# One scratch tensor for the split keys of two attention layers, written in two parts

**Trace summary.** The page is one execution under the profiler, slowest core; times in us unless marked ns, Lnnn a source line. Parts: engine busy times, 40 slices in busy tenths (PEclk is TensorE's granted clock), DMA queues, the critical chain, the costliest instruction groups (busy, mean ns, idle before and its releaser), DMA issues.

```text
span 658.4 us, 10821 instructions
## 1 busy us (share of the span) xinstructions
PE 568.1 (86%) x3536; PEld 450.4 (68%) x3536; DVE 464.4 (71%) x1168; ACT 436.2 (66%) x828; POOL 238.2 (36%) x499
## 2 busy tenths in 40 slices
PE   2430788799989999999999999999999999999896
PEld 1220566677777777778787777777777878767685
DVE  4360388579686868687786978686868788886464
ACT  3220565577678677868676767767786868679872
POOL 4520054445052524334352515151433344252130
PEclk9999998899999999999999999999999999999999
DMA  5556010400000000000000000000000000000000
GB/s 175 120 156 250 13 32 9 100 18 10 18 18 17 18 18 10 26 10 21 14 22 14 15 13 18 17 17 17 11 15 10 6 14 5 9 16 1 10 8 17
DMA packets 23554, 21.57 MB, mean 33 GB/s; under 512 B 9244, under 2 KB 22284, under 8 KB 22604
## 3 DMA queue, kind: packets, MB, share of 16 engines
q1 hardware_dynamic: 20428, 12.65, 6.7%
q0 software_dynamic: 2592, 7.49, 4.1%
q10 hardware_dynamic: 480, 0.75, 0.4%
HBM read 12.61 MB, written 5.24 MB: 27 GB/s over the span
## 4 chain that ended last, share of the span: by engine, by line
PE 62%; ACT 11%; DVE 10%; DMA 8%; issue 4%; SPq 4%; POOL 1%; DVEq 0%; ACTq 0%
PE bank L930 13%; PE bank L933 12%; PE bank L938 11%; PE bank L1016 7%; PE bank L1005 6%; DMA kd<-down_lo 5%; PE bank L932 5%; PE bank L981 4%; DMA qt<-mt 3%; ACT L884 2%; PE bank L977 2%; ACT pt L846 2%; DVE mx L1278 2%; ACT ht_hi L895 2%; SPq L488 1%
## 5 line engine op out<-in xcount | busy, mean ns | idle before, releaser
L1278 DVE TENSOR_REDUCE mx<-bank 128x4 f32<-128x512 f32 x192 | 127.3, 685 | 61.7 <-PE bank L977 53.0
L846 ACT ACTIVATE pt<-bank 128x512 f32<-128x512 f32 x192 | 108.0, 604 | 44.5 <-PE bank L1005 41.6
L1005 PE MATMUL bank<-qt,k 128*128 128x512 f32 x192 | 78.2, 440 | 48.7 <-DMA qt<-mt 37.6
L930 PE MATMUL bank<-w_r,at_hi 128*128 128x352 f32 x256 | 89.2, 349 | 8.7 <-DVE ht_lo L1421 7.3
L933 PE MATMUL bank<-w_r,at_lo 128*128 128x352 f32 x256 | 82.5, 323 | 0.0
L1005 PEld LDWEIGHTS bank<-qt,k 128*128 128x128 f32 x192 | 36.7, 198 | 64.0 <-issue 56.6
L895 ACT ACTIVATE ht_hi<-bank 128x512 fp32r<-128x512 f32 (+1 forms) x96 | 51.2, 540 | 32.5 <-PE bank L938 32.2
L930 PEld LDWEIGHTS bank<-w_r,at_hi 128*128 128x128 f32 x256 | 48.3, 189 | 30.2 <-ACT work L912 11.7
L1421 DVE TENSOR_TENSOR ht_lo<-bank,ht_hi 128x512 fp32r<-128x512 f32 (+1 forms) x96 | 58.6, 616 | 13.5 <-ACT ht_hi L895 11.9
L654 POOL TENSOR_TENSOR q<-a_xn,q 128x256 f32<-128x256 f32 x32 | 23.8, 744 | 122.1 <-ACT q L824 122.1
L1323 DVE SCALAR_TENSOR_TENSOR work<-bank,cw,work 128x176 f32<-128x176 f32 x128 | 44.4, 395 | 31.3 <-ACT work L912 15.5
(11 more groups left out here) (150 smaller groups left out, 1428.4 us busy)
## 6 DMA issues: line engine op xcount, KB each, us to landing
w_r<-in_w POOLq DMA_DIRECT2D x1, 3168.0 KB, 19.7
x<-in_x SPq DMA_DIRECT2D x16, 128.0 KB, 2.1
work<-in_w_up SPq DMA_DIRECT2D x2, 1024.0 KB, 6.2
k<-kd SPq DMA_DIRECT2D x128, 12.0 KB
out<-y SPq DMA_DIRECT2D x16, 128.0 KB, 1.7
w_r<-in_w POOLq DMA_DIRECT2D x1, 1536.0 KB, 7.0
k<-kd SPq DMA_DIRECT2D x56, 24.0 KB, 1.8
kd<-down_hi SPq DMA_DIRECT2D x2, 512.0 KB
```

What stands on the lines that cost most here:

```text
L846: act.activation(pt[:, g, :], PV[g % 2][:, :], ACT.Exp, scale=float(HD[L]) ** -0.5)\
L930: pe.matmul(o, a_hi, w_hi, start=first, stop=False, skip_group_check=free)
L1005: pe.matmul(PV[g % 2][:, :], k_[:, g, :], qt[b][:, g // (G[L] // 2), :], start=True, stop=True)\
L1278: dve.tensor_reduce(o, QK[(1 + m) % 2][:, :].rearrange("p (g t) -> p g t", t=T), AX.X, ALU.max, negate=True).then_inc(S["a_r"], step)
```

**Old kernel.**

| | us |
|---|---|
| median of 3 runs | 658.82 (658.3 to 659.65) |
| profiled execution, its own time | 660.16 |
| its span in the trace | 658.4 |
| TensorE (PE) busy | 568.1 (86%) |
| VectorE (DVE) busy | 464.4 (71%) |
| ScalarE (ACT) busy | 436.2 (66%) |
| GpSimd (POOL) busy | 238.2 (36%) |

**Reference program.**

```python
# layer 0: 4 key groups of head dimension 16;  layer 1: 8 key groups of head dimension 8
def xattn(q, kv):                      # 4 query heads share each key group; keys = values = context
    scores = einsum('bghsd,bgtd->bghst', q, k) / sqrt(head_dim)
    return einsum('bghst,bgtd->bghsd', softmax(scores), v)

x = x + tanh(g_xattn[0]) * (xattn0(layernorm(x), ctx) @ Wc.T + bc)
x = x + tanh(g_ffn[0])   * ffn0(layernorm(x))     # silu(gate) * up, best 2 of every 4 kept, then down
x = x + tanh(g_xattn[1]) * xattn1(layernorm(x), ctx)
x = x + tanh(g_ffn[1])   * ffn1(layernorm(x))     # 8 routed experts, best 2, and a shared one
```

**Change tried.**

`kd0` and `kd1` become one tensor `kd` in the layout of layer 1 (8 groups, 3 parts, 8 rows). It is written in two goes: the columns of the first four sequences (`HEAD`, now 4 T instead of 2 T) by SyncE right after `first_k0`, the rest by GpSimd where it wrote `kd1`. SyncE's wait for the whole scratch goes; in its place `load_k0` waits for the head at sequence 2 and for the rest at sequence 4. A layer-0 block of 48 rows read from `kd` holds two groups of 8 rows (high, high, low, and again), so the split queries of sequences 2 and later are laid out in the same order. The first load, rounding and subtraction of the context cover 512 columns instead of 256. The numbers in `TIMES` and `OWN` stay.

```diff
-        kd0 = nc.dram_tensor("kd0", (G0, 3, HD0, B * T), F32, kind="Internal").ap()
-        kd1 = nc.dram_tensor("kd1", (G1, 3, HD1, B * T), F32, kind="Internal").ap()
+        kd = nc.dram_tensor("kd", (G1, 3, HD1, B * T), F32, kind="Internal").ap()
...
-                "stage_keys_1": [10852],
+                "stage_rest": [10852],
...
+        def q0_part(a, i):
+            if i < 2:
+                return q0[:, :, :, HD0 * a:HD0 * (a + 1)]
+            return q0[:, :, :, 0:3 * HD0].rearrange("p j g (s a e) -> p j g s a e", a=3, s=2)[:, :, :, :, a, :]
+
+        def xn_part(i):
+            if i < 2:
+                return a_xn[:, :].rearrange("p (g j d) -> p j g d", g=G0, j=HPG)
+            return a_xn[:, :].rearrange("p (g j s e) -> p j g s e", g=G0, j=HPG, s=2)
+
-        HEAD = 2 * T
+        HEAD = 4 * T
...
             def load_k0(i, s):
+                if i == 2:
+                    sp.wait_ge(S["scratch_head"], 16 * 3)
+                elif i == 4:
+                    sp.wait_ge(S["scratch_rest"], 16 * 3)
                 for g in range(G0):
                     r = BLK0 * (g % 2)
                     sp.dma_start(k0[s][r:r + 3 * HD0, g, :].bitcast(F32),
-                                 kd0[g].rearrange("a d (b t) -> (a d) b t", t=T)[:, i, :]).then_inc(ld_k0[s], 16)
+                                 kd[2 * g:2 * g + 2, :, :, T * i:T * (i + 1)].rearrange("k a d t -> (k a d) t"))\
+                      .then_inc(ld_k0[s], 16)
...
             first_k0(1, 1, kh.bitcast(F32), kl.bitcast(F32))
 
-            def stage_keys():
-
-                sp.wait_ge(S["c_kh"], 2)
-                for a in range(2):
-                    sp.dma_start(kd0[:, a], kh.bitcast(F32)).then_inc(S["scratch_k0"], 16)
-                sp.wait_ge(S["c_kl"], 2)
-                sp.dma_start(kd0[:, 2], kl.bitcast(F32)).then_inc(S["scratch_k0"], 16)
-                sp.wait_ge(S["scratch_k0"], 16 * 3)
+            for a, part in enumerate((kh, kh, kl)):
+                sp.dma_start(kd[:, a, :, 0:HEAD], part[:, 0:HEAD].bitcast(F32)).then_inc(S["scratch_head"], 16)
...
                 sp.wait_ge(S["c_k1"], 2)
-                sp.wait_ge(S["scratch_k1"], 16 * 3)
...
-                if t == 0:
-                    stage_keys()
...
-            def stage_keys_1():
+            def stage_rest():
                 pool.wait_ge(S["c_kh"], 2)
                 pool.wait_ge(S["c_kl"], 2)
                 for a, part in enumerate((kh, kh, kl)):
-                    pool.dma_start(kd1[:, a], part.bitcast(F32)).then_inc(S["scratch_k1"], 16)
+                    pool.dma_start(kd[:, a, :, HEAD:], part[:, HEAD:].bitcast(F32)).then_inc(S["scratch_rest"], 16)
```

More of the change, by code:

```diff
@@ L146, in flamingo_block @@
         QK, PV, UP, DOWN = half_bank
-        kd0 = nc.dram_tensor("kd0", (G0, 3, HD0, B * T), F32, kind="Internal").ap()
-        kd1 = nc.dram_tensor("kd1", (G1, 3, HD1, B * T), F32, kind="Internal").ap()
+        kd = nc.dram_tensor("kd", (G1, 3, HD1, B * T), F32, kind="Internal").ap()
         names = """
-        ld_kt ld_small ld_up ld_down ld_wc ld_w13 ld_w2 scratch_k0 scratch_k1
+        ld_kt ld_small ld_up ld_down ld_wc ld_w13 ld_w2 scratch_head scratch_rest
         c_mem c_sel c_oh c_tg c_hi c_kh c_kl c_lo c_vec c_late c_k1
@@ L502, in load_k1 @@
                     sp.dma_start(k1[s][r:r + 3 * HD1, g, :].bitcast(F32),
-                                 kd1[g].rearrange("a d (b t) -> (a d) b t", t=T)[:, i, :]).then_inc(ld_k1[s], 16)
+                                 kd[g, :, :, T * i:T * (i + 1)].rearrange("a d t -> (a d) t")).then_inc(ld_k1[s], 16)
             sp.dma_start(kt_raw[:, 0:HEAD], ctx_t[:, 0:HEAD]).then_inc(S["ld_kt"], 16)
@@ L651, in attention_1 @@
                 d = HD[L]
-                q = q0 if L == 0 else q1
                 xv = a_xn[:, :].rearrange("p (g j d) -> p j g d", g=G[L], j=HPG)
-                pool.tensor_tensor(q[:, :, :, d:2 * d], xv, q[:, :, :, 0:d], ALU.subtract).then_inc(S["a_q_lo"], 1)
+                if L == 0:
+                    pool.tensor_tensor(q0_part(1, i), xn_part(i), q0_part(0, i), ALU.subtract).then_inc(S["a_q_lo"], 1)
+                else:
+                    pool.tensor_tensor(q1[:, :, :, d:2 * d], xv, q1[:, :, :, 0:d], ALU.subtract).then_inc(S["a_q_lo"], 1)
                 yield
@@ L766, in load_w2 @@
                 yield
-            merge("Pool", (attention_1, attention_2, ffn_1, ffn_2), (one_hot_1, late_constants, stage_keys_1, load_down, load_w13, load_w2))
+            merge("Pool", (attention_1, attention_2, ffn_1, ffn_2), (one_hot_1, late_constants, stage_rest, load_down, load_w13, load_w2))
         @block.scalar
@@ L804, in round_down @@
             def round_down():
-                act.wait_ge(S["scratch_k0"], 16 * 3)
-                act.wait_ge(S["scratch_k1"], 16 * 3)
+                act.wait_ge(S["scratch_head"], 16 * 3)
+                act.wait_ge(S["scratch_rest"], 16 * 3)
                 for s in range(2):
@@ L823, in attention_1 @@
                     act.wait_ge(S["c_late"], 12)
-                act.activation(q[:, :, :, 0:d].bitcast(F32R), xv, ACT.Copy).then_inc(S["a_q_hi"], 1)
-                yield
-                act.activation(q[:, :, :, 2 * d:3 * d].bitcast(F32R), xv, ACT.Copy).then_inc(S["a_q_hi2"], 1)
+                for a, name in ((0, "a_q_hi"), (2, "a_q_hi2")):
+                    if L == 0:
+                        act.activation(q0_part(a, i).bitcast(F32R), xn_part(i), ACT.Copy).then_inc(S[name], 1)
+                    else:
+                        act.activation(q1[:, :, :, d * a:d * (a + 1)].bitcast(F32R), xv, ACT.Copy).then_inc(S[name], 1)
+                    if a == 0:
+                        yield
                 yield
@@ L953, in attention_1 @@
                 wait(pe, "a_q_hi2", n)
[L954 to L958, removed]
+                for t, name in enumerate(("a_qt_ps", "a_qt_ps2")):
+                    if t:
+                        yield
+                    if L == 0:
+                        turn(QK[t], lambda j: q0[:, j, 2 * t:2 * t + 2].rearrange("p g b -> p (g b)"), HPG).then_inc(S[name], 1)
+                    else:
+                        turn(QK[t], lambda j: q1[:, j, 4 * t:4 * t + 4].rearrange("p g b -> p (g b)"), HPG)\
+                          .then_inc(S[name], 1)
                 def k_count(L, i):
```

**Outcome.** Faster: a run takes 2.8% less time than it did.

| | before | after |
|---|---|---|
| median, us | 658.79 (658.3 to 659.65, 4 runs) | 640.41 (640.09 to 641.72, 4 runs) |
| ratio, 95% interval | | 0.9723 [0.9707, 0.974] |
| profiled execution, its span | 660.16, 658.4 | 640.09, 638.3 |
| first copy of unit 1's maxima issued | 60.2 | 41.9 |
| TensorE goes on with unit 1 | 68.7 | 47.0 |

The kernel became 18.4 us faster (658.79 - 640.41). The slices of the page, to be laid beside those of before: TensorE's idle stretch at the start is short now, and the busy DMA slice moved forward.

A forecast was written before the change was run, and what follows sets the result against it. It took SyncE's wait for layer 0's scratch to bound the first 70 us, with TensorE near full from the twelfth slice on. 24 - 1.5 - 3 = 19.5 us off 658.8 gave 639 us, 632 to 648 us 8 times in 10.

The forecast's parts named there:

- one wait of SyncE: First 70 us: SyncE stands from 23.2 to 56.2 us until layer 0's scratch has landed; nothing else sets the pace.
- the residual of unit 0: Needed by TensorE before unit 1's product, done at 44.3 us; TensorE should go on at about 45 us, 24 us earlier.
- The change takes that wait away ... The copy can then go out at about 40 us.: SyncE's copy of unit 1's maxima, ready at 39.4 us, goes out at about 40 us once the scratch wait is gone.
- half as much scratch: Early scratch writes: the change writes half as much, named beside the removed wait, with no gain of its own given.
- The cost at the start: Wider first load, rounding and subtraction, plus three issues of about 0.6 us each before unit 0's maxima: 1 to 2 us.
- The weight load: 3.2 MB leaving at 47.6 us, beside maxima copies and key loads of units 2 and 3: 3 us TensorE can't fill.
- The predicted sum of 19.5 us: Whole kernel: 24 us gained at unit 1, less 1.5 at the start and 3 for the weight load.
- The strongest way to the other side: Small copies queue behind the weight load, TensorE goes on at 67.3 us: 661 us; slower by over 0.2%, chance 0.02.

**Why the prediction was right, and where its reason was not.**

The prediction was 639 us (632 to 648), and 640.41 us was measured. The main cause of the 18.4 us: SyncE could issue the copy of unit 1's maxima at 41.9 us instead of 60.2, ahead of the 3.2 MB weight load, which now leaves at 50.1 us, instead of behind it. TensorE needs these maxima to go on. SyncE could do so because the keys are now written to scratch in 8 groups of rows instead of 4, and because there is half as much to write. Writing in two goes, and dropping the wait, was not needed. With one scratch of 8 groups written in one go, and the wait left where it was, the kernel took 638.5 us; with the two goes and no wait, but two scratches and 4 groups for layer 0, 656.9 us.

**What held the start.** The prediction said that one wait of SyncE set the pace of the first 70 us, that TensorE would go on at about 45 us, and that the residual of unit 0 would then be the last thing it waits for. That held: TensorE went on at 47.0 us, released by that residual after a wait of 3.75 us, and from 26 to 70 us the chain that ended last passes through no DMA.

**The step that failed: "The change takes that wait away ... The copy can then go out at about 40 us."** The time came out (41.9 us), the reason did not. Ahead of the copy SyncE's stream also holds the key loads of unit 2. With the wait gone, but two scratches and 4 groups, the issue of those four loads took 12.1 us instead of the 1.7 to 3.0 us of quieter kernels: the copy went out at 52.8 us and landed 11.4 us later, beside the weight load. A wait was traded for a slow issue beside the same transfers. The rest of the change did the work. With one layout of 8 groups and still as many bytes (1.5 MB written that nobody reads) the copy went out at 47.2 us and the kernel took 641.0 us; with these bytes gone, which is the change, 41.9 us and 640.4 us. Whether the 8 groups help there by the writes or by the key loads that read them is not separated, and by what way GpSimd's writes hold the issue stays open.

What the shape does is shown where SyncE writes the whole scratch and waits for it. In the kernel before, SyncE's write kept 0.23 of the 16 DMA engines busy, at 53 GB/s, while little else ran (24 to 26 us); in 8 groups 0.46, at 106 GB/s; as single groups of 16 rows, with the same addresses, all of them, at 234 GB/s. The wait ended at 56.2 us with 4 groups, at 40.1 us with 8 groups and as many bytes, at 44.4 us with single groups. The Trainium skill states the rule in "DMA: Bandwidth & Descriptors", section "Why a DMA increments its semaphore by 16 and not by 1": a DMA runs on the largest number of engines, up to 16, that divides the size of the slowest dimension on both sides. For 4 groups, for 8, and for 16 rows that is 4, 8 and 16 engines, and the traces agree with their shares of 0.23, 0.46 and about 1. The prediction counted half as much scratch, and not the shape.

**Shape and bytes, each alone.** Written in one go, with the wait, the scratch in 8 groups and as many bytes as before took 641.3 us; in 4 groups and half the bytes 649.1 us. Both together, 638.5 us. They don't add up, because of a cliff: GpSimd issues the weight load at 47.6 to 52.0 us in all these kernels. A copy that is out before it landed in 1.6 to 4.8 us where TensorE waited for it, and TensorE went on by 50.2 us; one that came after it landed only about when the load did (65 to 69 us, or 58 us). With 4 groups and half the bytes the copy was issued at 47.95 us, the load at 47.79, and the copy took 9.6 us. With the old scratch written group by group it was issued at 47.15 us, the load at 47.74, and the copy took 1.6 us: that execution took 639.6 us, four others of the same kernel about 649. That these four fell off the same cliff is likely and not shown.

**The cost at the start** was put at 1 to 2 us and is 2.6: the first copy of unit 0's maxima went out at 23.3 us instead of 20.7. With SyncE's three scratch writes moved behind that copy the span fell from 638.3 to 636.6 us, one execution of each; the medians, 640.4 and 639.5 us, with ranges that overlap, don't settle how much of the cost reaches the end.

**The weight load** was charged with 3 us. It cost nothing that the trace shows: TensorE waits for no DMA between 45 and 100 us. The load landed in 11.0 us instead of 19.7, with no scratch writes beside it, and unit 2's copy came only at 60.3 us, about when it was in. In its place stands a cost that the prediction did not have: the queries of unit 2, which had lain ready during the old stall, are now made while TensorE waits (2.3 us). So of the 21.75 us at unit 1 (68.72 - 46.97), 19.3 are left when TensorE turns those queries (69.71 - 50.43), 20.05 at the last result of the two traces, and 18.4 between the medians. The predicted sum of 19.5 us was close with one cost too small, one too large and one missing, which is in part luck.

**The strongest way to the other side**, small copies held behind the weight load, is real: with the two goes alone the copy left at 52.8 us, the load at 52.0, and the kernel took 656.9 us. The changed kernel clears it by 8 us (41.9 against 50.1 us).

**What to carry to other kernels.**

When a wait for a transfer sets the pace, ask first why the transfer is slow, not only how to take the wait away. Here a share of the DMA engines that stood at a quarter while little else ran belonged to a write whose outermost dimension is 4. The shape of the access pattern was worth more than its bytes or its order: 8 groups with the same bytes won 18.8 us, half the bytes 10.5 us, and two goes without the wait 3.9 us, each to the kernel before on the same chip. Dropping the wait alone turned most of it into slow issues in the same instruction stream. And look for the next large load in time: here a small copy was safe ahead of it and held up behind it, so that a gain came or went by less than a microsecond.

**What the runs showed of the hardware.**

- SyncE's instruction that issues a DMA can itself be held up, and in the trace that looks like issue, not like a wait. Four key loads of 24 KB took 12.1 us to issue while GpSimd wrote 2.6 MB of scratch (4 groups for layer 0), 9.2 us while it wrote as much in 8 groups, 2.9 us in the changed kernel, where it wrote 1.1 MB, and 1.7 to 1.8 us where no such write ran. Busy DMA engines are not enough for it: beside the 3.2 MB weight load, with the engines' share at 1.14, four such loads were issued in 1.72 us. By what way the writes hold the issue stays open.
- Two copies of 4 KB each, issued by SyncE 0.16 us behind a load of 3.2 MB by GpSimd, took 9.6 us to land, against 1.6 us when issued 0.6 us ahead of it. The Trainium skill's "DMA: Bandwidth & Descriptors", section "Issuing engines are not separate DMA queues", says that DMAs run on the same 16 engines and interleave, whichever engine issued them. These 9.6 us agree with it in that SyncE's copy is slowed by GpSimd's load.
- A write of 4 groups kept a quarter of the DMA engines busy, but not at one rate: in the kernel with 4 groups and half the bytes the share was 0.24 at 53 GB/s from 24 to 26 us, and 0.25 at 107 GB/s from 40 to 42 us, with little else running.
